# Adding the residual by accumulating transfers, with the scan's input kept in PSUM and x loaded by tiles

## The diff under test

- b is written over ph in PSUM instead of into a tile in SBUF, ph gets 4 slots instead of 2 (the bank of the separate weight tile pw is given up, and the weights are turned in ph and py), and z and a get 4 slots. 1 - z is written straight into a.
- From group 3 on x is loaded by tiles of 256 KB, one a step, instead of 1024 KB every fourth step.
- For groups 0 to 13 the second load of x and the additions of GpSimd are gone. Instead GpSimd issues, when the four blocks of a group are turned back, four transfers that read x from DRAM and add it to out_sb; the group's store waits for them and stands one step later in SyncE's order. Groups 14 and 15 are added as before.

```diff
@@ -49,7 +49,7 @@
     EXTRA_BACK = range(54, 62)
-    H_SLOTS, BF_SLOTS, X_SLOTS, SCALE_SLOTS = 10, 12, 3, 12
+    H_SLOTS, BF_SLOTS, X_SLOTS, SCALE_SLOTS, GATE_SLOTS = 10, 12, 3, 12, 4
@@ -78,8 +78,8 @@
     Q_STEP = [6, 10] + [LAST_BACK[g - 2] + 1 for g in range(2, G)]
-    STORE_STEP = [LAST_BACK[g] + 2 for g in range(G - 1)]
-    AGAIN_STEP = [7, 11] + [LAST_BACK[g - 2] + 3 for g in range(2, G - 2)] + [50, 54]
+    STORE_STEP = [LAST_BACK[g] + 3 for g in range(G - 2)] + [LAST_BACK[G - 2] + 2]
+    AGAIN_STEP = {G - 2: 50, G - 1: 54}
@@ -95,7 +95,7 @@
         x = sb("x_ring", [P, X_SLOTS, TT, D], F32)
-        x_again = sb("x_again", [P, 2, BLOCKS, P], F32)
+        kernel_parts = sb("kernel_parts", [P, 2, BLOCKS * P], F32)
         wnat = sb("w_natural", [P, EB, 2, D], F32)
@@ -146,10 +146,8 @@
-        z = sb("z", [P, 2, GT], F32)
-        one_minus_z = sb("one_minus_z", [P, 2, GT], F32)
-        a = sb("a", [P, 2, GT], F32)
-        b = sb("b", [P, 2, GT], F32)
+        z = sb("z", [P, GATE_SLOTS, GT], F32)
+        a = sb("a", [P, GATE_SLOTS, GT], F32)
         h_first = sb("h_first", [P, 2, GT], F32)
@@ -157,13 +155,14 @@
         pz = ps("pz", [P, 2, TT, P], F32)
-        ph = ps("ph", [P, 2, TT, P], F32)
+        ph = ps("ph", [P, GATE_SLOTS, TT, P], F32)
         py = ps("py", [P, 2, TT, P], F32)
-        pw = ps("pw", [P, 2, KB, P], F32)
         tile_loaded = [sem(f"tile{i}_loaded") for i in range(2 * TT)]
-        x_loaded = [sem(f"x_loaded{i}") for i in range(X_SLOTS)]
-        x_again_loaded = [sem(f"x_again_loaded{i}") for i in range(2)]
+        third_loaded = sem("third_loaded")
+        x_loaded = [sem(f"x_loaded{i}") for i in range(2 * TT)]
+        x_added = [sem(f"x_added{i}") for i in range(2)]
         last_again_loaded = [sem(f"last_again_loaded{i}") for i in range(2)]
@@ -254,22 +253,22 @@
         def kernel_part(eb, part):
-
             at = (2 * (eb % 2) + part) * D
-            return flat(x_again[:, eb // 2])[:, at:at + D].rearrange("p (k c) -> p k c", k=KB)
+            return kernel_parts[:, eb // 2, at:at + D].rearrange("p (k c) -> p k c", k=KB)
...
+        ADDED = (G - 2) * EB
         def again_of(g):
-            return x_again[:, g % 2] if g < G - 2 else x_slot_as_blocks(g - 1)
+            return x_slot_as_blocks(g - 1)
         def wait_again(eng, g):
-            if g < G - 2:
-                eng.wait_ge(x_again_loaded[g % 2], (g // 2 + 1) * QUADS * 16)
-            else:
-                eng.wait_ge(last_again_loaded[g % 2], QUADS * 16)
+            eng.wait_ge(last_again_loaded[g % 2], QUADS * 16)
@@ -277,6 +276,13 @@
             return of[:, blocks, eb * BLOCK:(eb + 1) * BLOCK]
+        def w_bank(w, eb):
+            return ph[:, 2 + w] if eb == 1 else py[:, w]
+        def b_of(s, tiles=slice(0, TT)):
+            return flat(ph[:, s % GATE_SLOTS, tiles])
@@ -318,11 +324,15 @@
-            def load_group(g):
-                if g >= X_SLOTS:
-                    sp.wait_ge(xn_ready, (g - X_SLOTS + 1) * TT)
-                rows = x_in[g // CHUNKS, g % CHUNKS * GT:(g % CHUNKS + 1) * GT, :].rearrange("(t p) d -> p t d", p=P)
-                sp.dma_start(x[:, g % X_SLOTS], rows).then_inc(x_loaded[g % X_SLOTS], 16)
+            def load_third():
+                rows = x_in[2 // CHUNKS, 2 % CHUNKS * GT:(2 % CHUNKS + 1) * GT, :].rearrange("(t p) d -> p t d", p=P)
+                sp.dma_start(x[:, 2], rows).then_inc(third_loaded, 16)
+            def load_later(t):
+                sp.wait_ge(xn_ready, t - X_SLOTS * TT + 1 if t < 5 * TT else t - 2 * TT + 1)
+                rows = x_in[t // TT // CHUNKS, t % (TT * CHUNKS) * P:(t % (TT * CHUNKS) + 1) * P, :]
+                sp.dma_start(x_tile(t), rows).then_inc(x_loaded[t % (2 * TT)], 16)
@@ -350,19 +360,16 @@
             def load_again(g):
-
-                if g >= G - 2:
-                    sp.wait_ge(xn_ready, g * TT)
-                elif g >= 2:
-                    sp.wait_ge(out_ready, (g - 1) * EB)
-                else:
-                    sp.wait_ge(kq_ready, 2 * g + 2)
+                sp.wait_ge(xn_ready, g * TT)
                 for quad in range(QUADS):
                     sp.dma_start(again_of(g)[quad_parts(quad)], quad_rows(x_in, g, quad)).then_inc(
-                        (x_again_loaded if g < G - 2 else last_again_loaded)[g % 2], 16)
+                        last_again_loaded[g % 2], 16)
             def store(g):
-                sp.wait_ge(out_ready, g * EB + EB)
+                if g < G - 2:
+                    sp.wait_ge(x_added[g % 2], (g // 2 + 1) * QUADS * 16)
+                else:
+                    sp.wait_ge(out_ready, EB)
                 for quad in range(QUADS):
...
@@ -400,12 +407,12 @@
                     turn_q(0)
-                for g in range(G):
+                for g in (G - 2, G - 1):
                     if s == AGAIN_STEP[g]:
                         load_again(g)
-                if s % EB == 0 and s // EB + 3 < G:
-                    load_group(s // EB + 3)
-            sp.wait_ge(out_ready, LAST)
+                if s + X_SLOTS * TT < TILES:
+                    load_later(s + X_SLOTS * TT)
+            sp.wait_ge(out_ready, LAST - ADDED)
             sp.wait_ge(out_half_ready[0], 1)
@@ -467,6 +474,12 @@
+            def accumulate_x(g):
+                pool.wait_ge(turned_back, g * EB + EB)
+                for quad in range(QUADS):
+                    nc.gpsimd.dma_start(out_of(g)[quad_parts(quad)], quad_rows(x_in, g, quad), accum_op=ALU.add).then_inc(
+                        x_added[g % 2], 16)
             def add_x(k):
@@ -477,9 +490,7 @@
                 pool.wait_ge(one_minus_z_ready, s + 1)
-                if s >= 2:
-                    pool.wait_ge(h_ready, s - 1)
-                nc.gpsimd.tensor_scalar(a[:, s % 2], one_minus_z[:, s % 2], 1.0, A_EPS,
+                nc.gpsimd.tensor_scalar(a[:, s % GATE_SLOTS], a[:, s % GATE_SLOTS], 1.0, A_EPS,
                                         ALU.mult, ALU.add).then_inc(a_ready, 1)
@@ -501,7 +512,10 @@
                 for k in backs(s - 1):
-                    add_x(k)
+                    if k >= ADDED:
+                        add_x(k)
+                    elif k % EB == EB - 1:
+                        accumulate_x(k // EB)
                 if s - 1 in KERNEL_ROUND:
...
@@ -599,14 +613,14 @@
                     act.wait_ge(cols_ready, 1)
-                if s >= 2:
-                    act.wait_ge(b_ready, s - 1)
-                nc.scalar.activation(z[:, s % 2], flat(pz[:, s % 2]), ACT.Sigmoid, scale=unscale[:, 0, s % EB:s % EB + 1],
+                if s >= GATE_SLOTS:
+                    act.wait_ge(b_ready, s - GATE_SLOTS + 1)
+                nc.scalar.activation(z[:, s % GATE_SLOTS], flat(pz[:, s % 2]), ACT.Sigmoid, scale=unscale[:, 0, s % EB:s % EB + 1],
                                      bias=cols[:, s % EB:s % EB + 1]).then_inc(z_ready, 1)
                 act.wait_ge(z_ready, s + 1)
-                if s >= 2:
-                    act.wait_ge(a_ready, s - 1)
-                nc.scalar.activation(one_minus_z[:, s % 2], z[:, s % 2], ACT.Identity, scale=-1.0,
+                if s >= GATE_SLOTS:
+                    act.wait_ge(h_ready, s - GATE_SLOTS + 1)
+                nc.scalar.activation(a[:, s % GATE_SLOTS], z[:, s % GATE_SLOTS], ACT.Identity, scale=-1.0,
                                      bias=1.0).then_inc(one_minus_z_ready, 1)
...
@@ -780,7 +795,7 @@
                     dve.wait_ge(bh_ready, s + 1)
-                v.scalar_tensor_tensor(b[:, s % 2], flat(ph[:, s % 2]), bh_scaled[:, s % EB:s % EB + 1], z[:, s % 2],
+                v.scalar_tensor_tensor(b_of(s), b_of(s), bh_scaled[:, s % EB:s % EB + 1], z[:, s % GATE_SLOTS],
                                        ALU.add, ALU.mult).then_inc(b_ready, 1)
@@ -794,7 +809,7 @@
                 dve.wait_ge(b_ready, s + 1)
-                v.tensor_tensor_scan(h_of(s), a[:, s % 2], b[:, s % 2], start, ALU.mult, ALU.add).then_inc(h_ready, 1)
+                v.tensor_tensor_scan(h_of(s), a[:, s % GATE_SLOTS], b_of(s), start, ALU.mult, ALU.add).then_inc(h_ready, 1)
...
@@ -1044,10 +1060,10 @@
                     continue
-                if s >= 2:
-                    pe.wait_ge(b_ready, s - 1)
-                project_hi(ph[:, s % 2], 1, eb, g % 2)
-                project_lo(ph[:, s % 2], 1, eb, g % 2).then_inc(ph_done, 1)
+                if s >= GATE_SLOTS:
+                    pe.wait_ge(h_ready, s - GATE_SLOTS + 1)
+                project_hi(ph[:, s % GATE_SLOTS], 1, eb, g % 2)
+                project_lo(ph[:, s % GATE_SLOTS], 1, eb, g % 2).then_inc(ph_done, 1)
                 if s + 1 < EB:
```

More of the change, by code:

```diff
@@ L382, in _ @@
             sp.dma_start(kern[:], kern_in.rearrange("(k p) e -> p k e", p=P)).then_inc(kern_loaded, 16)
-            load_group(2)
+            load_third()
             for s in range(STEPS):
@@ L536, in split_w @@
                 act.wait_ge(w_turned, 2 * eb + w + 1)
```

(37 more changed lines are left out.)

## The computation

```python
xn = layernorm(x)                                  # over the 512 features
z = sigmoid(einsum('btd,ed->bte', xn, Wz) + bz)
h_tilde = einsum('btd,ed->bte', xn, Wh) + bh
# h_t = (1 - z_t + 1e-8) * h_(t-1) + z_t * h_tilde_t, along the sequence
h = scan(log(1.0 - z + 1e-08), z * h_tilde)
# xn and kernel rounded to float8_e4m3fn, product in float32, then bfloat16 and the bias
y = fp8_gemm(xn.astype(bfloat16), input_scale, kernel, kernel_scale).astype(bfloat16) + bias
out = x + h + y
```

## Where the time went without the edit

| What | Value |
|---|---|
| median of 3 runs | 420.22 us (420.05 to 420.33) |
| profiled execution, its time | 419.17 us |
| profiled execution, its span | 417.4 us |
| PE busy | 397.3 us (95%) |
| DVE busy | 353.0 us (85%) |
| ACT busy | 333.4 us (80%) |
| POOL busy | 329.7 us (79%) |
| DMA moved | 77.54 MB, mean 186 GB/s |
| chain that ended last | PE 73%, POOL 14%, DVE 5% |

### Its profile

How to read it: one execution, slowest core, us unless ns; L and a number is a source line. 1 busy time by engine, 2 the same in 40 slices (tenths; PEclk the granted TensorE clock), 3 DMA queues, 4 the chain that set the end, 5 groups by cost and what they waited for, 6 DMA issues and landing times.

```text
span 417.4 us, 6531 instructions
## 1 busy us (share of the span) xinstructions
PE 397.3 (95%) x1884; PEld 185.8 (45%) x1884; DVE 353.0 (85%) x510; ACT 333.4 (80%) x544; POOL 329.7 (79%) x405
## 2 busy tenths in 40 slices
PE   3999998999899999999999999999999999999991
PEld 2754443444344444444444444444444444444450
DVE  4887979999999999999878777877877779997985
ACT  3975799799788888878888888888788889997560
POOL 5587799999999999999988787878887786845642
PEclk9999999999999999999999999999999999999996
DMA  7947088667999999999999899999989999999844
GB/s 229 302 151 169 10 152 202 125 127 197 208 231 187 237 166 201 229 198 217 196 227 194 200 180 170 222 178 230 183 209 162 214 192 205 198 188 187 155 102 101
DMA packets 174260, 77.54 MB, mean 186 GB/s; under 512 B 98956, under 2 KB 165004, under 8 KB 174220
## 3 DMA queue, kind: packets, MB, share of 16 engines
q1 hardware_dynamic: 173136, 76.56, 89.8%
q10 hardware_dynamic: 1084, 0.53, 0.5%
HBM read 36.18 MB, written 16.78 MB: 127 GB/s over the span
## 4 chain that ended last, share of the span: by engine, by line
PE 73%; POOL 14%; DVE 5%; issue 3%; DMA 2%; ACT 1%; SPq 1%; POOLq 0%; DVEq 0%
PE py L974 11%; PE pz L962 10%; PE ph L962 10%; PE pz L957 10%; PE ph L957 10%; PE ph L956 10%; PE pz L956 10%; POOL xn L454 3%; POOL rstd L442 2%; POOL var_eps L437 2%; POOL a L482 2%; POOL minus_mean L439 1%; POOL kq L468 1%; POOL out_sb L475 1%; SPq L336 1%
## 5 line engine op out<-in xcount | busy, mean ns | idle before, releaser
L956 PE MATMUL ph<-x_hi,w_hi 128*128 128x512 f16 (+1 forms) x256 | 95.9, 376 | 1.9 <-DVE b L783 1.8
L956 PE MATMUL pz<-x_hi,w_hi 128*128 128x512 f16 x252 | 95.5, 379 | 1.3 <-DMA x_hi<-n_hi 0.9
L957 PE MATMUL ph<-x_hi,w_lo 128*128 128x512 f16 (+1 forms) x256 | 95.8, 376 | 0.0
L957 PE MATMUL pz<-x_hi,w_lo 128*128 128x512 f16 x252 | 95.5, 379 | 0.0
L475 POOL TENSOR_TENSOR out_sb<-out_sb,x_again 128x512 f32<-128x512 f32 x56 | 81.8, 1464 | 9.7 <-DMA x_again<-in_L_attn_x_dram 5.8
L604 ACT ACTIVATE z<-pz,cols,unscale 128x512 f32<-128x512 f32 x64 | 49.5, 773 | 40.1 <-PE pz L962 40.1
L454 POOL TENSOR_SCALAR xn<-x_ring,minus_mean,rstd 128x512 f32<-128x512 f32 x64 | 63.7, 996 | 7.0
L741 DVE TENSOR_TENSOR n_lo<-xn,n_hi 128x512 f16<-128x512 f32 x60 | 44.4, 740 | 29.0 <-ACT n_hi L546 28.3
L482 POOL TENSOR_SCALAR a<-one_minus_z 128x512 f32<-128x512 f32 x64 | 42.4, 662 | 33.2 <-ACT one_minus_z L609 30.5
L962 PE MATMUL pz<-x_lo,w_hi 128*128 128x512 f16 (+1 forms) x260 | 65.9, 376 | 0.6 <-DMA x_lo<-n_lo 0.6
L962 PE MATMUL ph<-x_lo,w_hi 128*128 128x512 f16 (+1 forms) x264 | 66.0, 373 | 0.0
(11 more groups left out here) (93 smaller groups left out, 541.6 us busy)
## 6 DMA issues: line engine op xcount, KB each, us to landing
x_ring<-in_L_attn_x_dram SPq DMA_DIRECT2D x14, 1024.0 KB, 6.3
x_again<-in_L_attn_x_dram SPq DMA_DIRECT2D x56, 256.0 KB, 4.8
out_dram<-out_sb SPq DMA_DIRECT2D x56, 256.0 KB, 4.8
x_ring<-in_L_attn_x_dram SPq DMA_DIRECT2D x16, 256.0 KB, 5.9
out_dram<-x_ring SPq DMA_DIRECT2D x4, 256.0 KB, 4.1
out_dram<-out_sb SPq DMA_DIRECT2D x6, 128.0 KB, 2.6
w_natural<-in_L_attn_Wz_dram SPq DMA_DIRECT2D x8, 64.0 KB, 3.8
w_natural<-in_L_attn_Wz_dram SPq DMA_DIRECT2D x4, 128.0 KB, 3.8
```

The costliest lines, as they stand in the source:

```text
L956: pe.matmul(dst, w_hi[:, w, kb, cut], x_hi[:, slot, tiles, kb], start=(kb == 0), stop=False)
L957: pe.matmul(dst, w_lo[:, w, kb, cut], x_hi[:, slot, tiles, kb], start=False, stop=False)
```

## Expected

TensorE was taken to bound the kernel; 420.2 us less 1.8 (gate b) and 0.2 (loads), plus 0.4 (tail), gave 418.6 us. The range was 416.8 to 423.8 us, 8 times in 10.

## Timing with the edit

The edit cost 8.7% of the run time.

The changed kernel takes 457.92 us (median of 4 runs, 454.46 to 461.70) against 420.13 us; the ratio is 1.0875 (95% interval 1.0801 to 1.0948). The profiled execution's span is 457.5 us. Runs of a kernel that lie over 1.5% above its fastest, here the one of 461.70 us, are counted as slow, and the ratios are formed without them.

What follows compares the result with a forecast made beforehand.

Steps and rivals of the forecast that it cites:

- TensorE is the limit, and relief elsewhere gives nothing in the middle: 120 to 200 and 280 to 360 us: TensorE is busy without a break, so relieving another engine there can't shorten the kernel.
- 1.8 us saved on the gate b: TensorE's waits for VectorE's b: four slots let the h projection run up to four steps ahead, saving 1.8 us.
- 0.2 us on the loads: TensorE's 1.5 us of waits for x_hi and x_lo: loads by tiles spread the 1 MB bursts, saving 0.2 us.
- An accumulating transfer was priced like a store, at 4.8 us: Group 13's tail: the transfer takes at least a store's 4.8 us; elsewhere, being dearer than a load, it limits the gain.
- 0.4 us for the tail: Last steps: issue, transfer and store of group 13 follow one another before group 15 reuses its buffer, costing 0.4 us.
- The way to a loss that the prediction named, 4 us by late transposes or late stores: Late stores of groups 12 and 13 or transposes late in the middle: 422.6 us; slower by over 0.2% had chance 0.34.
- GpSimd would be held long by the issuing: In the way to a loss: issuing four transfers in a row holds GpSimd long, a possible cause of the 4 us.

## Review

### Why the prediction was wrong

**The main cause.** The 56 accumulating transfers that GpSimd issues cost the time. With x loaded by SyncE and added by GpSimd as before, and the rest of the change kept, the kernel took 416.33 us; with the transfers it took 457.92 us. The transfers alone, put into the kernel before, made it 451.09 us. SyncE issues transposes that bring the normalised tiles to TensorE: x_hi and x_lo are their float16 high and low parts, x_q is their quantised form. The accumulating transfers run in a queue of their own beside the one in which SyncE's transposes go. The x_q transpose, issued at about the same moment, then lands after 13.9 us instead of 5.6 us, SyncE's fixed order runs late behind it, and the x_hi transpose that TensorE needs lands after 11.1 us instead of 6.4 us.

Between the profile with the transfers (457.5 us span) and the one with loads and additions as before (414.8 us) lie 42.7 us. TensorE's idle time is 33.8 us of it (52.1 against 18.3 us, span less busy time): 19.1 us between 120 and 360 us, where there was none, 14.1 us behind 360 us, and 0.6 us ahead of 120 us. The other 8.9 us is busy time that grew (405.4 against 396.5 us for the same 1884 matmuls), at a mean granted clock of 0.972 against 0.996. Three windows of the changed kernel in the last steps show both (length, then busy us of PE, PEld, DVE, ACT, POOL; clock, DMA share, GB/s):

```profile
390.00:400.00 10.00, 4.36 (x19) 1.77 (x18) 7.34 (x10) 6.46 (x11) 5.78 (x6) 0.89 1.32 190
400.00:410.00 10.00, 10.00 (x38) 4.02 (x36) 0.75 (x1) 7.31 (x12) 0.61 (x1) 0.77 1.45 188
410.00:420.00 10.00, 10.00 (x48) 4.54 (x47) 6.78 (x9) 6.70 (x11) 0.62 (x1) 1.00 1.11 155
```

TensorE stood for 5.6 of the 10 us from 390 us on. Then it is busy for the whole next 10 us, but with 38 matmuls instead of 48 and a mean granted clock of 0.77, which is a mix of its two levels, 2.4 and 1.2 GHz. In the last row it has 48 again at 1.00.

**TensorE is the limit, and relief elsewhere gives nothing in the middle: right.** With the transfers left out, and x not added to 14 groups, GpSimd is busy for 178.1 us instead of 329.7 us, and from 120 to 360 us TensorE is as full as before.

**1.8 us saved on the gate b and 0.2 us on the loads: the first came true, the second was not seen, and the gain was larger.** Four slots, b in PSUM and loads by tiles together, with x added as before, took 416.33 us against 419.48 us for the kernel before on the same chip, 3.2 us less. TensorE's wait for b, 1.8 us before, is gone. Its waits for x_hi and x_lo did not shrink: 1.5 us before, one of 1.9 us for x_lo here. What makes the rest of the 3.2 us was not taken apart.

**An accumulating transfer was priced like a store, at 4.8 us, and its effect on the transposes left out of the sum: this step failed.** The prediction said that such a transfer is dearer than a load and that the DMA engines are already busy, and then drew nothing from it but a smaller gain. It landed after 12.7 us. The DMA share, 1.02 and 1.04 in two stretches of the kernel before, doesn't tell which transfer will wait when another queue comes in. With plain copies of the same bytes in place of the accumulating transfers (x overwrites the block, and y and h of 14 groups are left out), still issued by GpSimd, the kernel took 436.5 to 464.6 us in four runs, and in the profiled one of 461.9 us TensorE stood for 22.7 us between 120 and 360 us. With these copies at the same place in SyncE's queue it took 424.28 us, and TensorE had no gap between 60 and 360 us; in ScalarE's queue it took 431.40 us, and TensorE lost 3.3 us between 120 and 360 us. So most of the loss in the middle of the run comes with GpSimd as the issuer, in a queue of its own, and not with the bytes or their place. The adding has its own price (145 against 93 us of packet time, summed over the 16 engines). The kernel's time doesn't settle what it costs: the fastest run with plain copies lies 18 us below the fastest with the adding (436.5 against 454.5 us), and two of the four lie above that one.

The Trainium skill, DMA: Bandwidth & Descriptors, section "Queues, rings and completion order", says that each DMA engine takes turns among the queues that have work for it, a whole packet at a time. The landing of the x_q transpose is in keeping with such turns: 13.9 us beside the accumulating transfers, 12.4 us beside plain copies in ScalarE's queue, 7.9 us with the copies ahead of it in its own queue, and 4.6 us with no such transfers. No run here shows how large a turn is.

**0.4 us for the tail: the mechanism was right, the size wrong by far.** The idle time of TensorE behind 360 us grew by 14.1 us. The prediction had the chain: issue, landing, store, reuse by group 15 within three steps of 6.9 us, 20.7 us in all. From the last turned block of group 13 to the landed store it measured 442.3 - 420.1 = 22.2 us, of which the transfer took 12.9 us. But SyncE's fixed order counts as well: the store of group 11 stood behind two x_q transposes that took 12.3 us. With quick plain copies in SyncE's queue (5.5 us to landing), VectorE still stood for 17.1 us on stores, and the kernel took 9.5 us more than with x not added to the 14 groups at all (424.28 against 414.82 us), 7.8 us of it idle time of TensorE behind 360 us. The sum needed the whole order of SyncE in the last steps, not one transfer's duration.

**The way to a loss that the prediction named, 4 us by late transposes or late stores, had the causes and not the size.** Both came true. The stores that VectorE waited for were those of groups 11 and 13, for 9.2 and 8.9 us, where the prediction named 12 and 13. That GpSimd would be held long by the issuing did not come true: it issued four transfers in 4.41 us and was busy for 54% of the span.

Open is why GpSimd's queue hurts SyncE's order more than ScalarE's does with the same plain copies: x_hi landed after 10.2 against 5.9 us, and TensorE waited for it for 19.4 us against not at all (GpSimd's figures are from the run of 461.9 us). The packets differ, 4,480 against about 29,600, but the accumulating transfers, with 29,568 packets in GpSimd's queue, hurt as well (x_hi after 11.1 us), so the number of packets alone doesn't explain it. Nor do the runs part a queue from the engine that issues into it.

### What to carry to other kernels

Before work moves from an engine that is not the limit to the DMA engines, ask which transfers the limiting engine waits for, and which queue they share. Here the transposes on the way to TensorE landed in time with the loads and stores in one queue, at a DMA share of 1.02, and late beside transfers in a second queue that in the middle of the run nobody needed soon. And where one engine issues everything in a fixed order, price a new wait in that order by what stands behind it, above all in the last steps, where buffers come round sooner.

### What the runs showed of the hardware

**With b in SBUF, VectorE's scan and GpSimd's operations lengthened one another; with b in PSUM they did not.** In the kernel before, with b in SBUF, full scans took from 1.26 to 2.34 us. Two of them, and GpSimd's power of one column that began under the second (start, us, what):

```profile
138.66 2.20 DVE L797 TENSOR_TENSOR_SCAN w_natural<-a,zero,b 128x512 f32<-128x512 f32 x1
...
299.57 1.28 DVE L797 TENSOR_TENSOR_SCAN w_natural<-a,w_natural,b 128x512 f32<-128x512 f32 x1
299.72 1.48 POOL L442 TENSOR_TENSOR rstd<-var_eps,minus_half 128x1 f32<-128x1 f32 x1
```

The first scan began while GpSimd's addition of x ran (138.51 to 139.78 us), and took 2.20 us. The second began ahead of GpSimd's operation and took 1.28 us, and then that operation took 1.48 us, where it took 0.55 us at 141.63 us with no scan beside it. With b in PSUM, and x still added by GpSimd, no full scan took over 1.28 us:

```profile
L807 DVE TENSOR_TENSOR_SCAN w_natural<-a,w_natural,ph 128x512 f32<-128x512 f32 x27 | 34.6, 1280 | 6.7 <-POOL a L491 3.3
```

The mean of that group of scans fell from 1630 to 1280 ns, GpSimd's power of one column from 916 to 562 ns, and its scale of one column from 540 to 191 ns; its addition of x rose from 1464 to 1565 ns. GpSimd's busy time fell from 329.7 to 265.4 us between the two kernels. The second one also loads x by tiles, but both lengths of a scan stand in the kernel before, under the same loads. The Trainium skill, SBUF — State Buffer, section "Who interferes with whom", says that a VectorE instruction with two inputs in SBUF contends with a GpSimd instruction that reads SBUF. The scan had two such inputs and now has one, and the traces agree.

**A transfer of 256 KB in 512-byte rows had many durations to landing:** 5.5 us as a plain copy in SyncE's queue (4.9 us as the second load of x, at other places in its order), 9.0 us in ScalarE's, 8.7 us in GpSimd's and 12.7 us in GpSimd's with the adding, all as medians of 56. The issuing held GpSimd for 2.65 us for four plain ones and 4.41 us for four accumulating ones.
